# Head-group scratch in transfer order, and paired 64-row scoring with three stacks in layer 0

## The edit

Both scratch tensors are laid out by group, part, element and head (the queries by half as well), so the weights, biases and rope tables of q and k are permuted by `QK`, and all heads of one element lie side by side. A wide stack is then loaded by three transfers instead of nine, since one transfer can repeat a part along rows; a narrow one by 12 and 12 for the remainders. Storing takes 11 transfers per row instead of 8. Layer 0 uses `NARROW` with three stacks; the maximum pass and the scores there run two heads at a time on rows 0 to 63 and 64 to 127. Loads of later stacks have a stream of their own in the order of SyncE.

```diff
+QK = np.array([(GH * g + h) * DH + d for g in range(NG) for d in range(DH) for h in range(GH)])
...
-WIDE = Stack([(0, 0, 3), (0, 1, 3), (0, 2, 3)], 1, [slice(64, 128)])
-NARROW = Stack([(0, 0, 2), (0, 1, 3), (0, 2, 2)], 2, [slice(32, 64), slice(96, 128)])
+WIDE = Stack([(0, 0, 3), (0, 1, 3), (0, 2, 3)], [(0, 3, 3, 0, 1)], 1, [slice(64, 128)])
+NARROW = Stack([(0, 1, 3), (0, 0, 2), (0, 2, 2)], [(0, 3, 1, 1, 0), (0, 2, 2, 0, 2)], 2, [slice(32, 64), slice(96, 128)])
...
+def repeated(block, step, reps, count, heads, width):
+
+    return bass.AP(tensor=block.tensor, offset=block.offset, ap=[[step * DH * GH * width, reps], [GH * width, DH * count], [1, heads * width]])
+
+
 def load_stack(net, sp, g, landed):
...
+    for e in range(form.groups):
+        row, h = 64 * e, e * form.wide
+        for a, count, reps, k, step in form.copies:
+            rows = slice(row, row + DH * count * reps)
+            for i in range(net.halves):
+                sp.dma_start(qs[rows, i, :, :], repeated(net.q_scr[n, gg, i, a, 0, h, 0:1], 0, reps, count, form.wide, HALF)).then_inc(landed, 16)
+            sp.dma_start(ks[rows, :, :], repeated(net.k_scr[n, gg, k, 0, h, 0:1], step, reps, count, form.wide, T)).then_inc(landed, 16)
+            row += DH * count * reps
+    if form.apart:
         load_apart(net, sp, g, landed)
...
-                n = HALF // (k1 - k0)
-                n = 4 if n >= 4 else n
-                row += [(t, k0, k1, h, n, i) for h in ((2, 0, 3, 1) if paired else range(0, GH, n))]
+                n = min(HALF // (k1 - k0), form.wide)
+                row += [(t, k0, k1, h, n, i) for h in (((2, 0, 3, 1) if n == 1 else (2, 0)) if paired else range(0, GH, n))]
...
+        def next_stacks(sp):
+
+            for g in range(1, NG * rows - net.stacks + 1):
+                e, ahead = group_from[g], g + net.stacks - 1
+                at = clock.at(begin[e]) + 0.6
+                yield max(at, arrivals[ahead // NG - 1].maxima[5] + 11.0) if ahead // NG > g // NG else at
+                sp.wait_ge(S["scores"], GH * (closes[e - 1] + 1))
+                if ahead // NG > g // NG:
+                    sp.wait_ge(arrivals[ahead // NG - 1].S["kept"], 16 * 11)
+                load_stack(net, sp, ahead, stack[ahead % net.stacks])
...
+                    side_by_side = [(bank, h0)]
+                    if paired:
+                        side_by_side.append((open_bank(pe, kind, e, n + 1), fills[e][n + 1][3]))
                     for j in range(heads):
-                        row, lane = form.lane(h0 + j)
-                        last = nc.tensor.matmul(bank[:, j * w:(j + 1) * w], qs[g % net.stacks][row:row + R, hf, lane, (t - 4 * hf) * P:(t - 4 * hf + 1) * P],
-                                                ks[g % net.stacks][row:row + R, lane, k0:k1], start=True, stop=not masks)
...
+                        for into, h1 in side_by_side:
+                            row, lane = form.lane(h1 + j)
+                            last = nc.tensor.matmul(into[:, j * w:(j + 1) * w], qs[g % net.stacks][row:row + R, hf, lane, (t - 4 * hf) * P:(t - 4 * hf + 1) * P],
+                                                    ks[g % net.stacks][row:row + R, lane, k0:k1], start=True, stop=not masks)
...
-        net.q_scr = nc.dram_tensor("q_scr", [B, NH, 3, DH, T], BF16, kind="Internal").ap()
-        net.k_scr = nc.dram_tensor("k_scr", [B, NH, 5, DH, T], BF16, kind="Internal").ap()
+        net.q_scr = nc.dram_tensor("q_scr", [B, NG, 2, 3, DH, GH, HALF], BF16, kind="Internal").ap()
+        net.k_scr = nc.dram_tensor("k_scr", [B, NG, 5, DH, GH, T], BF16, kind="Internal").ap()
...
-        with attention_memory(net, 8):
-            attention_layer(net, "band", root, Projection(net, ch, w, rope=True), ffns, arrivals, departures, halves)
+        with attention_memory(net, 8, NARROW, 3):
+            attention_layer(net, "band", root, Projection(net, ch, w, rope=True, part=net.arriving[3]), ffns, arrivals, departures, halves)
```

More of the change, by code:

```diff
@@ L95, in weights_of @@
         w = ipw[j * C:(j + 1) * C].T
-        l0 += [("l0_w" + n, w), ("l0_w" + n + "s", w[:, SWAP])]
+        l0 += [("l0_w" + n, w[:, QK]), ("l0_w" + n + "s", w[:, SWAP[QK]])]
     l0 += [("l0_wv", ipw[2 * C:].T), ("l0_wo", g["L0_attn_out_proj_w"].T),
@@ L99, in weights_of @@
            ("l0_mu_r", cols(g["L0_ffn_mu_r"])), ("l0_mu_k", cols(g["L0_ffn_mu_k"]))]
-    l1 = [("l1_w" + n, g["L1_attn_W" + n]) for n in "qkvo"]
-    l1 += [("l1_bq", cols(g["L1_attn_bq"])), ("l1_bk", cols(g["L1_attn_bk"])),
+    l1 = [("l1_w" + n, g["L1_attn_W" + n][:, QK] if n in "qk" else g["L1_attn_W" + n]) for n in "qkvo"]
+    l1 += [("l1_bq", cols(g["L1_attn_bq"][QK])), ("l1_bk", cols(g["L1_attn_bk"][QK])),
            ("l1_bv", row(g["L1_attn_bv"])), ("l1_bo", row(g["L1_attn_bo"])),
@@ L109, in weights_of @@
         w, b = g["L2_attn_W" + n], g["L2_attn_b" + n]
-        l2 += [("l2_w" + n, w), ("l2_w" + n + "s", w[:, SWAP]), ("l2_b" + n, cols(b)), ("l2_b" + n + "s", cols(b[SWAP]))]
+        l2 += [("l2_w" + n, w[:, QK]), ("l2_w" + n + "s", w[:, SWAP[QK]]), ("l2_b" + n, cols(b[QK])), ("l2_b" + n + "s", cols(b[SWAP[QK]]))]
     l2 += [("l2_wv", g["L2_attn_Wv"]), ("l2_wo", g["L2_attn_Wo"]),
@@ L162, in constants @@
     sign = np.where(np.arange(C) % 2 == 0, -1.0, 1.0)[:, None]
-    parts += [("rope_cos", np.cos(ang)), ("rope_sin", sign * np.sin(ang))]
+    parts += [("rope_cos", np.cos(ang)[QK]), ("rope_sin", (sign * np.sin(ang))[QK])]
     near = (k >= q % 64) & (k <= q % 64 + 64)
@@ L337, with __init__ @@
 class Stack:
-    def __init__(self, runs, groups, ones):
-        self.runs, self.groups, self.ones = runs, groups, ones
+    def __init__(self, runs, copies, groups, ones):
+        self.runs, self.copies, self.groups, self.ones = runs, copies, groups, ones
         self.wide = GH // groups
@@ L351, in loads, with pieces @@
     def loads(self, halves):
-        return (1 + halves) * len(self.runs) * self.groups + (3 * GH if self.apart else 0)
+        return (1 + halves) * len(self.copies) * self.groups + ((1 + halves) * GH if self.apart else 0)
     def lane(self, h):
         return 64 * (h // self.wide), h % self.wide
-    def pieces(self, h0):
+    def pieces(self):
         for e in range(self.groups):
@@ L362, in pieces @@
             for a, k, n in self.runs:
-                yield slice(row, row + DH * n), slice(h0 + e * self.wide, h0 + (e + 1) * self.wide), slice(a, a + n), slice(k, k + n)
+                yield slice(row, row + DH * n), slice(e * self.wide, (e + 1) * self.wide), slice(a, a + n), slice(k, k + n)
                 row += DH * n
-WIDE = Stack([(0, 0, 3), (0, 1, 3), (0, 2, 3)], 1, [slice(64, 128)])
-NARROW = Stack([(0, 0, 2), (0, 1, 3), (0, 2, 2)], 2, [slice(32, 64), slice(96, 128)])
+WIDE = Stack([(0, 0, 3), (0, 1, 3), (0, 2, 3)], [(0, 3, 3, 0, 1)], 1, [slice(64, 128)])
+NARROW = Stack([(0, 1, 3), (0, 0, 2), (0, 2, 2)], [(0, 3, 1, 1, 0), (0, 2, 2, 0, 2)], 2, [slice(32, 64), slice(96, 128)])
 @contextmanager
@@ L398 @@
 SMALL = 5000
+def repeated(block, step, reps, count, heads, width):
+    return bass.AP(tensor=block.tensor, offset=block.offset, ap=[[step * DH * GH * width, reps], [GH * width, DH * count], [1, heads * width]])
 def load_stack(net, sp, g, landed):
[L404 to L410, removed]
+    n, gg = divmod(g, NG)
+    form, qs, ks = net.form, net.qs[g % net.stacks], net.ks[g % net.stacks]
+    for e in range(form.groups):
[7 more added lines that the diff above has]
+    if form.apart:
         load_apart(net, sp, g, landed)
 def load_apart(net, sp, g, landed):
-    n, h0 = divmod(GH * g, NH)
+    n, gg = divmod(g, NG)
     for h in range(GH):
@@ L418, in load_apart @@
         row += 2 * DH * lane
-        sp.dma_start(net.kx[row:row + 2 * DH, g % net.stacks, lane, :], net.k_scr[n, h0 + h, 1:3].rearrange("a d t -> (a d) t")).then_inc(landed, 16)
-        for i in range(2):
-            sp.dma_start(net.qx[row + DH * i:row + DH * (i + 1), g % net.stacks, :], net.q_scr[n, h0 + h, 2, :, 0:net.halves * HALF]).then_inc(landed, 16)
+        sp.dma_start(net.kx[row:row + 2 * DH, g % net.stacks, lane, :], net.k_scr[n, gg, 1:3, :, h, :].rearrange("a d t -> (a d) t")).then_inc(landed, 16)
+        for i in range(net.halves):
+            sp.dma_start(net.qx[row:row + 2 * DH, g % net.stacks, i * HALF:(i + 1) * HALF],
+                         repeated(net.q_scr[n, gg, i, 2, 0, h, 0:1], 0, 2, 1, 1, HALF)).then_inc(landed, 16)
 class Projection:
@@ L545, in gpsimd @@
             pool.wait_ge(S["k_others"], 16 * 5)
-            pool.wait_ge(S["stored"], 16 * 3)
+            pool.wait_ge(S["stored"], 16 * 6)
             pool.wait_ge(S["v_ready"], 2)
@@ L562, in store_queries @@
         queue.wait_ge(S[("p1", "p2", "p3")[a]], 2 * i + 2)
-        queue.dma_start(net.q_scr[0, 0:GH, a, :, cs], self.part[0][0:GH * DH, a, cs]).then_inc(S[("q_first", "q_second")[i]], 16)
```

(68 more changed lines are left out.)

## The computation

```python
x = L0_attn_query
xn = _layernorm(x, axis=-1)
s = _L0_attn_ref(xn, L0_attn_in_proj_w, L0_attn_out_proj_w)      # rope, causal, a band of 250 keys
g = _silu(_L0_ffn_ref(xn, ...))
x = x + s * g
xn = _layernorm(x, axis=-1)
s = _L1_attn_ref(xn, L1_attn_Wq, L1_attn_bq, ...)                 # causal
g = _silu(_L1_ffn_ref(xn, ...))                                   # eight experts
x = x + s * g
...                                                               # layer 2 (full), layer 3 (Mamba, local window)
```

## Baseline

| | |
|---|---|
| median of 3 runs | 1823.65 us (1816.38 to 1825.64) |
| the profiled execution | 1823.39 us, span 1821.6 us on core 4 |
| core 0, core 2, core 6 | 1807.8, 1536.0, 1538.7 us |
| mean granted TensorE clock, core 4 | 0.928 |
| TensorE busy 90 to 600 us (layer 0) | 401.69 of 510 us, clock 0.91 |
| TensorE busy 600 to 1410 us (layer 1) | 682.52 of 810 us, clock 0.96 |
| stack transfers over both layers | queries 186 of 96 KB, keys 90 of 192 KB |

### Its profile

One profiled execution on the slowest core, in us unless ns is written; L12 is line 12 of the kernel. 1 busy time (PEld: TensorE's weight loads), 2 busy tenths in 40 slices (PEclk: granted clock), 3 DMA queues, 4 the chain that ended last, 5 costly groups with the idle time before them and its releaser, 6 DMA issues. The chain is left out here.

```text
span 1821.6 us, 31371 instructions; the slowest of 8 cores (65.2 to 1821.6 us)
## 1 busy us (share of the span) xinstructions
PE 1436.0 (79%) x11149; PEld 847.4 (47%) x11197; DVE 1082.4 (59%) x2619; ACT 886.4 (49%) x2036; POOL 444.2 (24%) x586
## 2 busy tenths in 40 slices
PE   1688888777886688888888978878888637798996
PEld 0345545434543444443444445544444334566564
DVE  1867776565755755568655654365555335686674
ACT  0355565533564256455565554435555424356364
POOL 0435354342343112012110122101010001550510
PEclk9889999879997899999999998999999858899999
DMA  5312213233211210211111111310010200140130
GB/s 148 99 28 74 55 28 86 42 82 82 63 28 32 68 27 1 73 27 28 27 24 51 27 27 27 98 28 12 17 28 1 94 4 9 47 122 20 46 93 15
DMA packets 62377, 86.04 MB, mean 47 GB/s; under 512 B 13664, under 2 KB 39392, under 8 KB 60896
## 3 DMA queue, kind: packets, MB, share of 16 engines
q1 hardware_dynamic: 60160, 81.21, 17.2%
q10 hardware_dynamic: 2016, 2.36, 0.5%
HBM read 52.70 MB, written 17.30 MB: 38 GB/s over the span
## 5 line engine op out<-in xcount | busy, mean ns | idle before, releaser
L1298 ACT ACTIVATE prob<-ps_st 128x384 f32<-128x384 f32 (+3 forms) x1184 | 466.0, 446 | 589.2 <-PE ps_st L1211 525.8
L1331 DVE TENSOR_REDUCE mhalf<-mx 128x1 f32<-128x384 f32 (+3 forms) x868 | 498.4, 617 | 294.4 <-PE mx L1272 251.9
L1269 PE MATMUL mx<-ks,qs 125*128 125x384 bf16 (+3 forms) x1088 | 321.6, 335 | 120.3 <-DVE g_tok L1917 53.4
L1391 POOL TENSOR_SCALAR_AFFINE_SELECT prob<-prob 128x512 f32<-128x512 f32 (+2 forms) x332 | 203.9, 626 | 769.5 <-ACT prob L1298 769.5
L1211 PE MATMUL ps_st<-qs,ks 128*128 128x384 bf16 (+3 forms) x1136 | 290.9, 310 | 33.1 <-ACT prob L1298 23.0
L1197 PE MATMUL ps_o<-prob,vst 128*32 128x128 f32 (+3 forms) x2784 | 232.2, 420 | 4.6 <-POOL prob L1391 3.3
L1269 PEld LDWEIGHTS mx<-ks,qs 125*128 125x128 bf16 x1088 | 108.8, 101 | 250.5 <-issue 76.8
L1211 PEld LDWEIGHTS ps_st<-qs,ks 128*128 128x128 bf16 x1184 | 106.6, 100 | 129.1 <-ACT prob L1298 72.2
L1975 PE MATMUL mx<-stream 128*128 128x128 f32 x1024 | 144.7, 285 | 6.3 <-DVE g_tok L1917 3.6
L1975 PEld LDWEIGHTS mx<-stream 128*128 128x128 f32 x1024 | 132.6, 196 | 34.3 <-issue 28.4
L1948 PE MATMUL mx<-xn_ch,stream 128*128 128x512 f32 x256 | 116.9, 601 | 3.5 <-ACT stream L1934 3.2
(11 more groups left out here) (403 smaller groups left out, 2062.0 us busy)
## 6 DMA issues: line engine op xcount, KB each, us to landing
qs<-q_scr SPq DMA_DIRECT2D x186, 96.0 KB
ks<-k_scr SPq DMA_DIRECT2D x90, 192.0 KB
lkt<-o SPq DMA_DIRECT2D x64, 64.0 KB, 2.0
k_scr<-stream SPq DMA_DIRECT2D x15, 256.0 KB, 3.3
k_scr<-part SPq DMA_DIRECT2D x15, 256.0 KB, 4.5
stream<-stream SPq DMA_DIRECT2D x3, 1025.0 KB, 9.0
lve<-lv SPq DMA_DIRECT2D x6, 512.0 KB, 4.8
qs<-neg SPq DMA_DIRECT2D x168, 4.0 KB, 1.8
```

Source lines behind the costliest of these rows:

```text
L1269: last = nc.tensor.matmul(bank[:, j * w:(j + 1) * w], qs[g % net.stacks][row:row + R, hf, lane, (t - 4 * hf) * P:(t - 4 * hf + 1) * P], ks ...
L1298: nc.scalar.activation(prob[:, b % PROBS, h, 0:q1 - q0], ps_st[:, u % 3, 0:q1 - q0], ACT.Exp, scale=scale).then_inc(S["exped"], 1)
L1331: nc.vector.tensor_reduce(mhalf[:, e % 2, h0:h0 + heads, t - 4 * hf, part], bank[:, 0:heads * (k1 - k0)].rearrange("p (n w) -> p n w", n=h ...
L1391: nc.gpsimd.affine_select(some, some, [[0, GH], [step, z - a]], ALU.is_ge, 0.0, base=base + step * a, channel_multiplier=-step).then_inc(S ...
```

## A guess before measuring

TensorE, running its instructions in one order, was taken to set layer 0's pace. Terms: -29 - 29 + 13 + 5 + 3 - 3 = -40 us, with the clock -45, giving 1778 us, range 1742 to 1810.

## Measured

Slower: a run takes 11.8% more time than it did.

The kernel after takes 2034.94 us (median of 4 runs, 2033.71 to 2039.44) against 1820.38 us of before on the same chip: a ratio of 1.1181 with an interval of 1.1142 to 1.122, so 214 us slower. The profiled execution has a span of 2033.6 us on core 4.

A forecast was written before the change was run, and what follows sets the result against it.

The forecast's parts named there:

- fewer, larger transfers: Layer 1, which keeps two stacks: perhaps 3 us gained from fewer, larger transfers, an estimate.
- twelve more small ones: Start of layer 0: the first scores wait for twelve more small transfers, +3 us.
- The two savings that it counted on, 29 us each: Layer 0: about 29 us less waiting for stacks, and 29 us less for the maximum pass with two heads side by side.
- 5 us for longer waits for the exponentials: Layer 0 scores: a pair needs two free score banks of three, so the 13.0 us of waits grow by 5 us.
- The 34.0 us of waits that three stacks were to remove: Layer 0 maximum pass: 13 waits for stacks not landed; three stacks, fetched a group earlier, remove about 29 us.
- The prediction's own case against itself: Layer 0 pairs do not overlap: maxima save nothing, scores cost 71 us more, about 1868 us; chance of slower 0.08.
- the 13 us put down for scores as two matmuls: Layer 0 scores on TensorE: twice the 544 instructions at 0.59 each, so 71 us become 84, +13 us.
- the 29 us saved by the maximum pass: Layer 0 maximum pass on TensorE: 71 us of matmuls, two heads side by side at ratio 0.59, save 29 us.
- a half-height matmul at 0.59 of a full-height one: Layer 0 on TensorE: 64-row matmuls of 128 columns cost 37 ns where a full-height one would cost 62.
- a gain of 5 us: Granted clock, 0.91 in layer 0: fewer gaps raise it a little, taking the sum from -40 to -45 us.

## Looking back

### Why the prediction was wrong

The prediction was 1778 us, 45 us faster, with three stacks removing waits and pairs of heads saving TensorE time. The kernel became 214 us slower, and 163 of them are in layer 0. The step that failed most is the one on the transfers: it took "fewer, larger transfers" for a gain of 3 us and twelve more small ones for a loss of 3 us, and priced neither how few DMA engines the new transfers would use nor the time to issue them. Cutting the transfers so that more engines carry them gave 116 us back, and going back to full-height stacks with such transfers another 80. The two savings that it counted on, 29 us each, did not arise either. Of its small terms one held: 5 us for longer waits for the exponentials, measured 3.7.

**Main cause: the large transfers run on few DMA engines.** The prediction did not look at the shape of a transfer. With a leading dimension of 3 repeats a load kept 0.20 of the 16 engines busy at 80 GB/s, with 4 groups a store 0.26; before the change the shares were 0.77 and 0.79. The Trainium skill states why on the page "DMA: Bandwidth & Descriptors", in the section "Why a DMA increments its semaphore by 16 and not by 1": the number of engines is the largest one up to 16 that divides the slowest dimension of both access patterns. By that rule a load with 3 repeats gets three engines and a store over 4 groups four, and the trace's 3.2 and 4.2 agree. With the transfers cut so that none has a short leading dimension, and all else as changed, the share in such windows was 0.77 for loads and 0.57 for stores, and the kernel took 1918.48 us: 116 us less. With full-height stacks in layer 0 the same cut was worth 244 us (2082.4 against 1838.22). Layer 1, where nothing but the scratch and its transfers changed, lost 47 us and had them back with the cut (892.8 us before, 939.8 after, 895.8 cut). With the slow transfers its time is not settled: with the same code it took 975.3 us beside full-height stacks in layer 0, and 991.2 us with another order of issues there. Cutting the loads alone gave 85 us, the stores as well another 31.

**Slow transfers also hold the engine that issues them.** The prediction gave the start of layer 0 3 us for twelve more small transfers. The first scores started 58 us later (140.19 us instead of 81.81). TensorE waited 45.3 us of this for the negated maxima of the first batch, which stood on SyncE behind stores of 2.1 us each and two stacks of 13 to 14 us. Spread over more engines, the query stores took 0.47 us each and a stack about 10.

**The waits for stacks stayed, and longer ones came.** The 34.0 us of waits that three stacks were to remove became 38.5 us of waits for stacks and 101.5 us for negated maxima in layer 0. Issuing the maxima ahead of the loads did not help. With the transfers cut the kernel took 1938.5 us instead of 1918.48. With them as changed, layer 0 ended 7 us later, its waits for maxima fell to 70.3 us and those for stacks rose to 90.6. (The kernel took 2090.72 us, but most of its loss lies in layer 1, which this order does not touch.) Over layer 0 SyncE is not full, its issues add up to 379 of 669 us; but what a batch needs comes in a row, and the order only decides what of it waits.

**The second cause is the half-height stack, in part by its issues on SyncE.** With all transfers cut, the kernel took 1918.48 us with half-height stacks and 1838.22 with full-height ones: 80 us. Leaving out 12 of the 24 transfers of a stack, with the matmuls kept, gave 28 us back (1890.49 us). The rest is placed but not taken apart: in layer 0 it is 24 us of idle time, most visible as 31 us until the first scores start and one wait of 27 us for the first stack of the last row, and 29 us in which TensorE is busy longer (425.0 us instead of 395.5, at a granted clock of 0.86 instead of 0.91). The prediction had no term for it.

**The sum for TensorE missed at both ends.** The prediction's own case against itself, that the two heads of a pair would not overlap (about 1868 us), did not come: they overlap. At full clock a pair's scores of 384 columns and their remainders each start 0.16 to 0.18 us apart, and the 13 us put down for scores as two matmuls did not arise: 0.34 us per two heads, against 2 x 0.16 before. But the 29 us saved by the maximum pass did not arise either. TensorE's timeline after the change (start, duration):

```profile
338.56 0.34 PE L1230 MATMUL ps_st<-qs,ks 64*128 64x384 bf16 x2
338.74 0.33 PE L1237 MATMUL ps_st<-qx,kx 64*128 64x384 bf16 x2
338.90 0.33 PE L1294 MATMUL mx<-ks,qs 61*128 61x384 bf16 x2
339.16 0.40 PE L1300 MATMUL mx<-band_qk_bf,ident_bf 128*128 128x134 bf16 x4
339.49 0.34 PE L1294 MATMUL mx<-ks,qs 61*128 61x384 bf16 x2
339.76 0.40 PE L1300 MATMUL mx<-band_qk_bf,ident_bf 128*128 128x134 bf16 x4
```

and before it, one head of the maximum pass with its masks:

```profile
244.01 0.33 PE L1269 MATMUL mx<-ks,qs 125*128 125x384 bf16 x1
244.17 0.28 PE L1272 MATMUL mx<-band_qk_bf,ident_bf 128*128 128x134 bf16 x2
244.29 0.38 PE L1211 MATMUL ps_st<-qs,ks 128*128 128x256 bf16 x2
```

A half-height pair followed by another takes 0.16 us, but followed by the full-height masks 0.26, and the four masks take 0.33 against 2 x 0.12. So two heads with masks take 0.59 us, against 2 x 0.28 = 0.56 before. The Trainium skill says on the page "TensorEngine Tiling (Array Packing)", under "Key Properties", that changing the tiling mode drains TensorE; the 0.1 us at each change of height agrees. The prediction priced a half-height matmul at 0.59 of a full-height one. This ratio was read from a stretch in which half-height matmuls follow each other, and carried to one where they alternate; and that row is of 64*64 matmuls in f32, while the pairs are 64*128 in bf16.

**The clock went the other way.** The forecast had it rise with fewer gaps, a gain of 5 us. With more gaps the granted clock of layer 0 fell from 0.91 (60 to 566 us) to 0.79 (60 to 729 us), and TensorE's busy time there rose from 396 to 446 us.

### What to carry to other kernels

Before counting transfers or bytes, read the leading dimension of each transfer on both sides, and look at the DMA share in a window where one is in flight: here a stack loaded by three large transfers on three engines of 16 was in flight for 18 us, and by six smaller ones on twelve for 8. Where one engine issues all transfers, sum up its issue time per batch as for any other engine; where a batch's issues come in a row, moving them about only moved the wait here. A saving by half-height matmuls was seen where they follow each other (0.16 us for two heads), not where full-height ones stood between the pairs (0.59 us against 0.56).

### What the runs showed that was not expected

- A store in a queue of slow transfers took SyncE 2.1 us to issue on average, against 0.75 us for one of twice the size before, and one in layer 1 took 8.3 us.
- Full-height stacks with the slow transfers (2082.4 us) were slower than half-height ones with three stacks (2034.94 us), while with fast transfers they were faster by 80 us. In layer 0 the slow transfers cost 164 us with two full-height stacks (734.75 against 571.01 us) and 81 with three half-height ones (729.36 against 648.60): the third stack may hide a part of the slow loads, but height and number of stacks were not tried apart.
- Layer 1 has the same code in three kernels with slow transfers and took 939.8, 975.3 and 991.2 us. In the slowest, the end of a stack's loads ran at a share of 0.06 of the 16 engines, one engine; the cause is open.
